# A decoder layer with experts: ranks copied out of PSUM, rows asked for earlier, first weights in four pieces, one turned copy over two engines

**Profiler page.** How to read it: one execution, slowest core, us unless ns; L and a number is a source line. 1 busy time by engine, 2 the same in 40 slices (tenths; PEclk the granted TensorE clock), 3 DMA queues, 4 the chain that set the end, 5 groups by cost and what they waited for, 6 DMA issues and landing times. The chain is left out here.

```text
span 2427.6 us, 52094 instructions
## 1 busy us (share of the span) xinstructions
PE 2286.2 (94%) x17506; PEld 1442.2 (59%) x17507; DVE 1394.4 (57%) x3552; ACT 1053.8 (43%) x1432; POOL 304.7 (13%) x516
## 2 busy tenths in 40 slices
PE   7999999999999999999999999999999999699998
PEld 4556555655465556545564556555655565488897
DVE  2488347843685458634883378346844686244444
ACT  1246514651366226622564246514661366233332
POOL 1100011101110110111011100011001100122222
PEclk9999998999899999999999989999999899899999
DMA  7530034102510161006200440025102510644552
GB/s 226 175 126 23 2 128 160 45 2 80 187 67 2 47 219 67 2 11 221 79 23 11 157 140 27 1 93 196 45 2 80 187 67 2 210 167 173 173 171 103
DMA packets 115384, 236.18 MB, mean 97 GB/s; under 512 B 18590, under 2 KB 42271, under 8 KB 112960
## 3 DMA queue, kind: packets, MB, share of 16 engines
q1 hardware_dynamic: 111728, 224.55, 26.9%
q0 software_dynamic: 3408, 8.41, 0.9%
HBM read 160.66 MB, written 73.17 MB: 96 GB/s over the span
## 5 line engine op out<-in xcount | busy, mean ns | idle before, releaser
L1100 ACT ACTIVATE es<-ps 128x1024 f32<-128x1024 f32 (+1 forms) x704 | 660.1, 983 | 338.9 <-PE ps L732 254.2
L1289 DVE TENSOR_REDUCE craw<-ps 128x1 f32<-128x512 f32 x1024 | 641.3, 684 | 177.2 <-PE ps L695 165.8
L695 PE MATMUL ps<-hk,hq 64*128 64x512 f32 x1024 | 299.1, 491 | 15.5 <-DMA hq<-scr_qc 8.7
L760 PE MATMUL ps<-es,vca 128*17 128x256 f32 x4096 | 276.7, 382 | 1.2
L1286 DVE TENSOR_REDUCE craw<-ps 128x1 f32<-128x512 f32 (+3 forms) x512 | 218.8, 485 | 55.2 <-PE ps L691 51.4
L695 PEld LDWEIGHTS ps<-hk,hq 64*128 64x128 f32 x1024 | 141.9, 195 | 179.8 <-DVE craw L1289 114.6
L730 PE MATMUL ps<-hq,hk 64*128 64x512 f32 x1024 | 238.3, 429 | 1.6 <-ACT es L1100 1.6
L607 POOL TENSOR_SCALAR_AFFINE_SELECT es<-es 128x256 f32<-128x256 f32 x256 | 99.4, 406 | 1046.2 <-ACT es L1100 1046.2
L732 PE MATMUL ps<-mrow,minus 64*128 64x512 f32 x1024 | 219.4, 394 | 0.0
L1587 ACT ACTIVATE hT<-ph,b1s 128x128 f32<-128x128 f32 x312 | 89.2, 369 | 202.3 <-PE ph L1550 202.3
L760 PEld LDWEIGHTS ps<-es,vca 128*17 128x17 f32 x4096 | 93.9, 96 | 115.0 <-issue 62.4
(11 more groups left out here) (202 smaller groups left out, 2787.0 us busy)
## 6 DMA issues: line engine op xcount, KB each, us to landing
w1s<-in_w1T SPq DMA_DIRECT2D x39, 1024.0 KB, 5.3
hk<-scr_kc SPq DMA_DIRECT2D x64, 512.0 KB, 5.3
scr_kc<-staged SPq DMA_DIRECT2D x16, 1024.0 KB, 4.7
scr_qc<-staged SPq DMA_DIRECT2D x32, 512.0 KB, 4.5
scr_q<-staged SPq DMA_DIRECT2D x32, 512.0 KB, 5.7
hq<-scr_qc SPq DMA_DIRECT2D x64, 256.0 KB, 4.8
hq<-scr_q SPq DMA_DIRECT2D x64, 256.0 KB, 4.2
hk<-scr_k SPq DMA_DIRECT2D x64, 256.0 KB, 5.2
```

The lines of the kernel that those rows point to most:

```text
L695: last = mm(pb, hq[i][at, T + t * P:T + (t + 1) * P], hk[i][at, T + half * BANK:T + (half + 1) * BANK], start=True, stop=True)
L760: last = mm(z[row:row + VW, (2 - len(tiles)) * P:2 * P], (va if own else vca)[:, j, p * HB + a, :], weights, start=n in (0, NSELF), stop=n ...
L1100: nc.scalar.activation(es[:, k % ERING, :].rearrange("p (a c) -> p a c", a=HB)[:, :, 0:w], eslot[k % 2][:].rearrange("p (a c) -> p a c", a ...
L1289: last = v.reduce_max(craw[p % 2][:, t, a:a + 1, half], pb, AX.X)
```

**Old kernel.**

| what | value |
| --- | --- |
| runs, median (lowest to highest) | 2431.48 us (2428.71 to 2431.67) |
| profiled execution, its own time | 2429.6 us |
| its span | 2427.6 us |
| TensorE busy | 2286.2 us (94%) |
| DVE, ACT, POOL busy | 57%, 43%, 13% |
| first TensorE work; loop from; experts' first product | 11.7, about 50, 2113.7 us |
| load of wqkT, 2048 KB, issue to landing | 8.7 us |
| w1s, 1024 KB, and xin, 128.5 KB, per tile, median to landing | 5.3 and 4.1 us |

**Reference program.**

```python
x = _layernorm(x + linear_attn(x))      # (8, 512, 256): relu features, 16 heads of 64
x = _layernorm(x + self_and_cross(x, ctx))   # softmax, 16 heads of 16, causal over 512 and over 1024 context rows
# experts: one of 8 for each of the 4096 rows
logits = xf @ gate_w.T + gate_b
top1 = jnp.argmax(logits, axis=-1)
h = jax.nn.relu(xf @ w1[e].T + b1[e])        # 256 -> 1024
y = h @ w2[e].T + b2[e]                      # 1024 -> 256, kept where top1 == e
x = _layernorm(x + out)
```

**Modification.** The counts of `rank` are copied to SBUF, and the slot is released with that copy. `g0` waits for the third relu only, and for the fourth before its last row tile; both products take the row tiles in the outer loop. `x1T` becomes two jobs, emptied by ScalarE and VectorE, and the first projection waits for the second half before its second matmul. The first weights come as four loads, three of them behind the random features. In the experts the row load stands ahead of the weight load in the queue, Pool makes the base of the next tile before it sends the one before, and TensorE no longer waits for b2.

```diff
-("x1T", "A", 1, ("attn1",)),
+("x1a", "A", 1, ("attn1",)), ("x1b", "D", 1, ("attn1",)),
...
-            sp.dma_start(wqkT_s, wqkT.rearrange("(j p) c -> p j c", p=P)).then_inc(s_wqk, 16)
+            wqk_v = wqkT.rearrange("(j p) c -> p j c", p=P)
+            sp.dma_start(wqkT_s[:, 0:WJ], wqk_v[:, 0:WJ]).then_inc(s_wqk[0], 16)
             sp.wait_ge(s_zrf, 1)
...
             sp.dma_start(rfbd[LD:P, :, LD:P], rf_v[1]).then_inc(s_rf, 16)
+            for n in range(1, 4):
+                sp.dma_start(wqkT_s[:, n * WJ:(n + 1) * WJ], wqk_v[:, n * WJ:(n + 1) * WJ]).then_inc(s_wqk[n], 16)
...
-            pe.wait_ge(s_wqk, 16)
             pe.wait_ge(s_rf, 32)
-            for n in range(4):
-                q, c = n // 2, n % 2
-                for j in range(NPAIR):
...
+            for q in range(2):
+                for n in range(2):
+                    pe.wait_ge(s_wqk[2 * q + n], 16)
+                    for c in range(2):
+                        for j in range(n * WJ, (n + 1) * WJ):
...
-                        for half in range(2):
-                            for i in range(NT):
+                        for i in range(NT):
+                            if m == 0 and i == NT - 1:
+                                pe.wait_ge(s_act, cur(b, N_ACT, 0))
+                            for half in range(2):
...
-                pe.wait_ge(s_act, cur(b, N_ACT, 0))
+                pe.wait_ge(s_act, cur(b, N_ACT, ACT_AT["kf2"] - N_ACT))
                 job(b, "g0", gprod(0))
...
-                job(b, "x1T", turn(x1))
-                def proj(w, m):
+                job(b, "x1a", turn_half(x1, 0))
+                job(b, "x1b", turn_half(x1, 1))
+                def proj(w, m, leads=False):
                     def fill(t):
                         for c in range(KC):
+                            if leads and c == 1:
+                                pe.wait_ge(s_dve, cur(b, N_DVE, DVE_AT["x1b"]))
...
-                nc.scalar.activation(x1T[:], t[:].rearrange("p (c t) -> p c t", c=KC), ACT.Copy).then_inc(s_act, 1)
+                nc.scalar.activation(x1T[:, 0, :], full("x1a"), ACT.Copy).then_inc(s_act, 1)
...
                 low_part("kc1", 1, 1, TC_)
+                v.tensor_copy(x1T[:, 1, :], full("x1b")).then_inc(s_dve, 1)
...
                 t = full("rank")
-                within, total = t[:, 0:NT * E].rearrange("p (i e) -> p i e", i=NT), t[:, NT * E:(NT + 1) * E]
+                v.tensor_copy(ranked[:], t[:, 0:(NT + 1) * E]).then_inc(s_dve, 1)
+                dve.wait_ge(s_dve, cur(b, N_DVE, DVE_AT["rank"]))
+                within, total = ranked[:, 0:NT * E].rearrange("p (i e) -> p i e", i=NT), ranked[:, NT * E:(NT + 1) * E]
...
-                v.tensor_tensor(place[:], place[:], total, ALU.add).then_inc(s_dve, 1)
+                step(v.tensor_tensor(place[:], place[:], total, ALU.add))
...
-        IN_DMA, W2_DMA = 16, (E + 1) * 16
+        IN_DMA, W2_DMA = 16, E * 16
...
-                    sp.wait_ge(s_ha, tt * (2 * NH2) + (2 + i) * NH2)
-                    sp.sem_inc(s_pace, 1)
-                    load_weights(sp, eid, w1s, b1s, w1T, b1p, s_w, following, 1 - i)
                     sp.wait_ge(s_base, tt * 2 + (i + 1))
                     sp.sem_inc(s_pace, 1)
                     sp.wait_ge(s_xt, tt * 2 + (i + 1))
                     sp.sem_inc(s_pace, 1)
                     load_rows(following, 1 - i)
+                    sp.wait_ge(s_ha, tt * (2 * NH2) + (2 + i) * NH2)
+                    sp.sem_inc(s_pace, 1)
+                    load_weights(sp, eid, w1s, b1s, w1T, b1p, s_w, following, 1 - i)
...
+                if former is not None:
+                    pool.wait_ge(s_out[i], former)
+                    pool.sem_inc(s_sent, 1)
                 nc.gpsimd.tensor_copy(home[i][:], xin[i][:, :, C]).then_inc(s_base, 1)
-                if former is not None:
-                    pool.wait_ge(s_out[1 - i], former)
-                    pool.sem_inc(s_sent, 1)
+
+            def send(t, i):
...
+            with pool.Fori(0, NTILE // 2 - 1) as tt:
+                begin(tt * 2 + 2, 0, tt * IN_DMA + 2 * IN_DMA, tt * ROWS + ROWS)
+                send(tt * 2 + 1, 1)
+                begin(tt * 2 + 3, 1, tt * IN_DMA + 2 * IN_DMA, tt * ROWS + ROWS)
+                send(tt * 2 + 2, 0)
```

More of the change, by code:

```diff
@@ L65 @@
 FORMER = {name: former for name, _, _, former in JOBS}
-HALF = {"qc1": 0, "q1": 1, "proj0": 0, "proj1": 1}
+HALF = {"x1a": 0, "x1b": 1, "qc1": 0, "q1": 1, "proj0": 0, "proj1": 1}
 ACT_AT = {name: sum(who in "AB" for _, who, _, _ in JOBS[:n + 1]) for name, n in JN.items()}
@@ L317, in attentions @@
         below = sb("below", [P, E + 1, E])
+        ranked = sb("ranked", [P, (NT + 1) * E])
         place = sb("place", [P, E])
@@ L341, in attentions @@
         s_const = sem("s_const")
-        s_wqk = sem("s_wqk")
+        s_wqk = [sem(f"s_wqk{n}") for n in range(4)]
         s_zrf = sem("s_zrf")
@@ L388, in attentions @@
         block = ctx.enter_context(nc.Block())
+        WJ = NPAIR // 2
         LOADS = 42
@@ L627, in _ @@
             pe.sem_inc(s_av, NEXP)
-            pe.wait_ge(s_wqk, 16)
             pe.wait_ge(s_rf, 32)
-            for n in range(4):
-                q, c = n // 2, n % 2
-                for j in range(NPAIR):
-                    last = mm(ps[n][:, j * P:(j + 1) * P], wqkT_s[:, q * NPAIR + j, c * P:(c + 1) * P],
-                              rfbd[:, j, :], start=True, stop=True)
-                last.then_inc(s_wprod, 1)
+            for q in range(2):
[3 more added lines that the diff above has]
+                        for j in range(n * WJ, (n + 1) * WJ):
+                            last = mm(ps[2 * q + c][:, j * P:(j + 1) * P], wqkT_s[:, q * NPAIR + j, c * P:(c + 1) * P],
+                                      rfbd[:, j, :], start=True, stop=True)
+                        if n == 1:
+                            last.then_inc(s_wprod, 1)
             def ready(b, name, act=None, dve=None, hold=False):
@@ L930, in turn, with turn_half, fill @@
                     return fill
+                def turn_half(src, c):
+                    def fill(t):
+                        for i in range(NT):
+                            last = tr(t[:, i * P:(i + 1) * P], src[:, i, c * P:(c + 1) * P], ident[:])
+                        return last
+                    return fill
                 pe.wait_ge(s_ln, cur(b, 2, 1))
-                job(b, "x1T", turn(x1))
-                def proj(w, m):
+                job(b, "x1a", turn_half(x1, 0))
+                job(b, "x1b", turn_half(x1, 1))
+                def proj(w, m, leads=False):
                     def fill(t):
                         for c in range(KC):
+                            if leads and c == 1:
+                                pe.wait_ge(s_dve, cur(b, N_DVE, DVE_AT["x1b"]))
                             last = mm(t[:, 0:T], w[:, c, m * P:(m + 1) * P], x1T[:, c, :],
@@ L949, in rows @@
                     return fill
-                job(b, "qc0", proj(wcq_s, 0), act="x1T")
+                job(b, "qc0", proj(wcq_s, 0, True), act="x1a")
                 job(b, "q0", proj(wq_s, 0))
@@ L1069, in _ @@
                 high_part("kc1", 1, 1, TC_)
-                t = full("x1T")
-                nc.scalar.activation(x1T[:], t[:].rearrange("p (c t) -> p c t", c=KC), ACT.Copy).then_inc(s_act, 1)
+                nc.scalar.activation(x1T[:, 0, :], full("x1a"), ACT.Copy).then_inc(s_act, 1)
                 high_part("qc0", 3, 0, T)
@@ L1138, in _ @@
             steps = [0]
-            NSTEP = 69
+            NSTEP = 70
             dve.sem_inc(s_ln, 2)
@@ L1447, in experts @@
         s_in = [sem(f"e_in{i}") for i in range(2)]
+        s_b2 = sem("e_b2")
         s_xt = sem("e_xt")
@@ L1470, in _ @@
             load_rows(0, 0)
-            sp.dma_start(b2s[:], b2.rearrange("e c -> (e c)").unsqueeze(0).broadcast_to([P, E * C])).then_inc(s_w2, 16)
+            sp.dma_start(b2s[:], b2.rearrange("e c -> (e c)").unsqueeze(0).broadcast_to([P, E * C])).then_inc(s_b2, 16)
             with sp.Fori(0, NTILE // 2) as tt:
@@ L1493, in _, with begin @@
             out_rows = out.rearrange("b t c -> (b t) c")
-            pool.wait_ge(s_w2, W2_DMA)
-            def tile(t, i, landed, former=None):
+            pool.wait_ge(s_b2, 16)
+            def begin(t, i, landed, former=None):
                 pool.wait_ge(s_in[i], landed)
@@ L1515, in tile @@
                         bounds_check=B * T - 1, oob_is_err=False).then_inc(s_out[i], 16)
[L1517 to L1520, removed]
+            ROWS = TH * 16
+            begin(0, 0, IN_DMA)
+            begin(1, 1, IN_DMA)
+            send(0, 0)
+            with pool.Fori(0, NTILE // 2 - 1) as tt:
[3 more added lines that the diff above has]
+                send(tt * 2 + 2, 0)
+            begin(NTILE - 1, 0, (NTILE // 2 + 1) * IN_DMA, NTILE // 2 * ROWS)
+            send(NTILE - 2, 1)
+            send(NTILE - 1, 0)
             for i in range(2):
```

**Outcome.** Run time went down by 2.2%.

The kernel after took 2375.19 us median (2371.72 to 2380.16, 4 runs) against 2430.64 us before; the ratio is 0.9778, 95% interval 0.976 to 0.9796, so 55 us less. The profiled execution has a span of 2376.3 us, 51.3 us under that of before.

The account below looks back on a forecast made before the run. TensorE, busy 94% of the span, was taken to set the pace, so its closed idle time counts: 18 + 8 + 14 + 3.5 + 4 - 0.3, about 47 us off 2431.5, gives 2384 us, range 2372 to 2400.

Parts of the forecast that it names:

- The ranks: First product of a batch: its wait for the last routing step, 18.1 us in 7 waits, goes; 18 us less.
- The turned copy: First projection: ACT's copy holds it 8.9 us in 8 waits; halves hide under transposes and product, 8 us back.
- The expert rows: Expert tiles: rows asked for before the weights, base made before sending; 11.9 us in 20 waits goes, 14 us taken.
- The bias load: First expert product: the 4.0 us wait before it is the bias load, no longer waited for; 3.5 us less.
- The weights in pieces: Kernel start: three quarters of the first multiplying can run while the last piece lands, though that lands later; 4 us less.
- The rival: Experts: Pool's wait for the former scatter stretches tiles from 7.75 to 9 us, costing 47 us, 2445 us; slower 0.03.

**Why the prediction was right in its total and wrong in two of its terms.**

The change takes 55 us off, mainly for two reasons: the bank of the ranks comes free earlier, worth 29 us (with the routing reading the counts in PSUM again the kernel took 2404.3 us, against 2375.2), and the expert rows are asked for ahead of the 1 MB of weights, worth 15.5 us (with the weights first again 2390.7 us). The forecast was 2384 us, 47 off, from TensorE's waits added up. That the total came so near is partly luck: one term was 11 us too small and another, of 8 us, did not come at all.

- The ranks, copied out of PSUM so that the next batch's first product need not wait for the routing; forecast 18 us: right mechanism, size too small. The term counted the 2.6 us wait in 7 batches, 18.0 us, which came back whole when the copy was taken out. It left out what the wait does to TensorE's clock: right behind it the clock falls to 1.2 GHz, and the product of 7.13 us takes 8.83, 11.9 us in 7 batches. Not all of that is won by the copy. Without the wait six of the seven batches have a slow stretch 10 us in, worth 9.9 us in all, which is absent with the wait; and with the wait the time from the first score products on is 6.6 us longer. The net of the clock is 8.6 us in the two profiled executions, 11 by the medians. Why the slow stretches move was not isolated.
- The turned copy, the transposed rows that leave PSUM over two engines in halves and no longer over ScalarE alone; forecast 8 us: this step failed. The wait for the copy did shrink, from 8.9 to 2.0 us, but with the copy whole again the kernel took 2369.9 us, 5 less, and the intervals leave room for 2 us of gain at most. The step took a shorter wait for a shorter batch. Instead the next wait in the batch, of the first score product for its stored and reloaded queries, was 15.0 us and not the 8.3 of the whole copy, and behind that longer wait TensorE ran at half clock: 64 records from there on in 20.2 us instead of 18.9. Up to the first score product the split still had 1.0 us a batch, as much as the first projection gained by running at full clock in all 8 batches and not in 3; behind it the clock took 1.2 back. That the second stretch comes from the wait is shown: with products of no use in the wait it was gone in all 8 batches. Most of the time so saved was lost again in a longer stretch 80 us into the batch, whose cause no run isolates. The Trainium skill, on the page "TensorE: Matmul & The Clock Gate" under "HAM oscillation — how this bites in real kernels", describes waits for data that throw TensorE back to its low clock in every turn of a loop. The trace agrees in kind, at 0.50 granted behind the 1.88 us wait and in 6 of 8 batches; the waits of the page's example last about 3 to 5 us, and here shorter ones were enough.
- The expert rows, forecast 14 us: right in size. The tiles, before 7.25 and about 8.26 us in turn, are all 7.25 us behind the first, and the experts from their first product to the end take 296.4 us instead of 313.9. The forecast gave it to queue and Pool together. It is the queue alone: with Pool's order taken back the kernel took 2376.2 us, the same, though the rows were again asked for 7.6 us into a tile; with the queue's order taken back the waits returned, 27.4 us in 20 with the first. Rows behind the weights landed in 4.1 us by the median before, ahead of them in 2.0. The Trainium skill, page "DMA: Bandwidth & Descriptors", "Queues, rings and completion order", has descriptors of one ring consumed in order; the trace agrees.
- The bias load, which TensorE no longer waits for; forecast 3.5 us: the wait fell from 4.0 to 0.7 us. In the profiled execution the first expert product got 1.0 us longer, 5.78 to 6.74, at the low clock that the 15.9 us wait before it left; in the six other kernels with this part it took 5.2 to 5.8 us, so that this loss does not belong to the change.
- The weights in pieces, forecast 4 us: TensorE's first features start at 18.00 us instead of 22.17, 4.2 us.
- The rival, that Pool's wait for the former scatter stretches the tiles: it did not happen. Pool did wait 3.7 us a tile (137.2 us in 37 waits) for it, and the rows were still asked for 4.3 us into a tile and needed at 10.8.

The parts undone one by one and the 4.2 us at the start add to 45 of the 55 us (29, 15.5, 1, minus 5, 4); each part is known to some 6 us either way, and the weights in pieces, the bias load and the earlier start of a batch's first product ahead of the last relu were not undone by themselves. The two profiled executions, 51 us apart, add up by stage: 4.2 us at the start, 21.2 in the routing wait and the bias wait, 11.9 in the first products, 8.7 up to the first score product and 17.4 in the experts, less 3.3 in the stretch 10 us into a batch and 8.9 from the first score products on. Runs of one kernel alone differ by 8 us (2371.7 us at a mean granted clock of 0.968, 2380.2 at 0.965), so that a part worth 5 us is not settled to its sign.

**What to carry to other kernels.**

When TensorE waits in a loop, expect the wait to cost more than its length, and look for where the slow clock goes when the wait is gone: here seven waits of 2.6 us cost 29 us and not 18. Before shortening one wait, look for the next one down the same chain, above all a store and reload, since the engine may only arrive earlier and stand there longer. And a small transfer that is needed soon belongs ahead of a big one that is needed later, in the same queue.

**What had not been expected.**

A wait as short as 1.9 us was followed by half clock (0.50 granted) in 6 of 8 batches, while with the copy whole the waits at the same place, 0.8 to 1.6 us, never were. Two still shorter waits close together could do it too: with the copy whole, the first projection, behind waits of 1.2 and 1.1 us with 1.1 us of work between them, ran at half clock in 5 of 8 batches, 3.68 us instead of 1.98. Filling the wait of 1.9 us with work of no use cost no time that can be measured: 2372.2 us with 16 products more, 2375.2 without.
